# Layer 0 of a four-layer vision kernel: band loads of four image columns in place of eight

**Trace summary.** The page is one execution under the profiler, slowest core; times in us unless marked ns, Lnnn a source line. Parts: engine busy times, 40 slices in busy tenths (PEclk is TensorE's granted clock), DMA queues, the critical chain, the costliest instruction groups (busy, mean ns, idle before and its releaser), DMA issues. The chain is left out here.

```text
span 508.2 us, 7103 instructions; the slowest of 8 cores (502.2 to 508.2 us)
## 1 busy us (share of the span) xinstructions
PE 436.6 (86%) x2645; PEld 326.7 (64%) x2645; DVE 296.8 (58%) x608; ACT 185.8 (37%) x361; POOL 60.2 (12%) x44
## 2 busy tenths in 40 slices
PE   2779979799969659789989999799979998879983
PEld 1367757577667544344968776577669996759551
DVE  3894888867875739174232514654213422997797
ACT  4456306232432032114511103423402230796395
POOL 7410054000000000007210000030000000120011
PEclk9879979989999888999957989899989999999998
DMA  8600000624080956127790070013457832000002
GB/s 239 211 2 0 1 1 1 169 78 118 16 226 12 262 129 146 37 75 205 197 342 39 1 190 0 1 64 163 194 123 161 156 86 70 0 2 1 1 14 82
DMA packets 33433, 48.47 MB, mean 95 GB/s; under 512 B 5528, under 2 KB 29048, under 8 KB 32696
## 3 DMA queue, kind: packets, MB, share of 16 engines
q1 hardware_dynamic: 32376, 46.78, 33.1%
q10 hardware_dynamic: 1024, 1.25, 0.8%
HBM read 30.03 MB, written 17.99 MB: 94 GB/s over the span
## 5 line engine op out<-in xcount | busy, mean ns | idle before, releaser
L532 PE MATMUL psum<-stream_high,wconv_high 128*98 128x392 f32 (+1 forms) x184 | 64.3, 349 | 18.1 <-DVE stream_low L766 18.1
L162 PE MATMUL psum<-small_consts 128*128 128x320 f32 x186 | 61.4, 478 | 12.6 <-DMA small_consts<-small_in 10.1
L532 PE MATMUL psum<-stream_high,wconv_low 128*98 128x392 f32 (+1 forms) x184 | 62.6, 340 | 0.0
L532 PE MATMUL psum<-stream_low,wconv_high 128*98 128x392 f32 (+1 forms) x184 | 62.6, 340 | 0.0
L162 PEld LDWEIGHTS psum<-small_consts 128*128 128x128 f32 x186 | 37.1, 209 | 29.4 <-DMA small_consts<-small_in 10.1
L532 PEld LDWEIGHTS psum<-stream_high,wconv_high 128*98 128x98 f32 x184 | 32.7, 178 | 28.1 <-DVE stream_low L766 21.6
L573 PE MATMUL psum<-band,vt 112*32 112x336 f32 (+6 forms) x312 | 41.1, 650 | 10.8 <-DMA band<-image 10.8
L573 PEld LDWEIGHTS psum<-band,vt 112*32 112x32 f32 x312 | 21.5, 132 | 30.2 <-issue 27.3
L532 PEld LDWEIGHTS psum<-stream_low,wconv_high 128*98 128x98 f32 x184 | 32.8, 178 | 3.1
L532 PEld LDWEIGHTS psum<-stream_high,wconv_low 128*98 128x98 f32 x184 | 32.6, 177 | 3.4
L1895 POOL CAST hq<-act 128x448 fp8e5<-128x448 f16 x14 | 10.1, 721 | 156.7 <-DVE act L2099 126.1
(11 more groups left out here) (291 smaller groups left out, 840.6 us busy)
## 6 DMA issues: line engine op xcount, KB each, us to landing
band<-image SPq DMA_DIRECT2D x30, 224.0 KB, 3.9
image<-prob SPq DMA_DIRECT2D x12, 392.0 KB, 4.5
turn<-rowf SPq DMA_DIRECT2D x6, 768.0 KB, 3.3
colin<-turn SPq DMA_DIRECT2D x12, 336.0 KB
m<-m_in SPq DMA_DIRECT2D x1, 3584.0 KB, 21.4
band<-image SPq DMA_DIRECT2D x12, 176.0 KB, 3.7
ma<-ma_in SPq DMA_DIRECT2D x1, 1624.0 KB, 24.3
band<-taps_in SPq DMA_DIRECT2D x1, 1372.0 KB, 12.2
```

The costliest lines, as they stand in the source:

```text
L162: nc.tensor.matmul(out[:, 0:WARM_COLS], s.k["ident"][:, :], s.small_consts[:, 0:WARM_COLS], start=True, stop=True)
L532: last = nc.tensor.matmul(ps(key)[0:2 * TAPS, 0:2 * pairs * QV], wconv[w][:, first:first + 2 * TAPS], rows if pairs == QC else rows[:, :, ...
```

**Starting point.**

- time, median of 3 runs: 513.61 us (512.96 to 515.76)
- span of the profiled execution: 508.2 us, slowest of 8 cores (502.2 to 508.2 us)
- busy: PE / DVE / ACT / POOL: 436.6 / 296.8 / 185.8 / 60.2 us
- idle of PE just before L573, ended by DMA band<-image: 10.8 us in 3 waits
- first and last gather matmul (L573): 112.6 to 212.8 us
- clears of `image` (L452): 14 issues, 3.53 to 13.6 us
- stores `image<-prob` (L471): 12 issues, from 90.2 to 192.1 us
- loads `band<-image` (L484): 42 issues, from 94.9 to 201.3 us
- queue of all these transfers: q1, 46.78 MB, 33.1% of 16 engines' span

**Task.**

```python
def _L0_conv_ref(x, w_qkv, b_qkv, w_dm, b_dm, bias_table, w_proj, b_proj):
    # NUM_HEADS = 3, WIN = 7, PAD = 3, hd = 32
    qkv = jnp.einsum('oc,bchw->bohw', w_qkv, x) + b_qkv[None, :, None, None]
    ...
    qk = jnp.concatenate([(q * scale).reshape(B * nh, hd, H, W), k.reshape(B * nh, hd, H, W)], axis=1)
    attn = jax.lax.conv_general_dilated(qk, w_dm, ..., padding=[(PAD, PAD), (PAD, PAD)]) + b_dm[...]
    attn = attn.reshape(B, nh, WIN * WIN, H, W) + bias_table.T.reshape(1, nh, WIN * WIN, 1, 1)
    attn = jax.nn.softmax(attn, axis=2)
    v_pad = jnp.pad(v, ((0, 0), (0, 0), (0, 0), (PAD, PAD), (PAD, PAD)))
    vw = jnp.stack([v_pad[..., i // WIN:i // WIN + H, i % WIN:i % WIN + W] for i in range(WIN * WIN)], axis=3)
    out = jnp.sum(vw * attn[:, :, None], axis=3).reshape(B, C, H, W)
    return jnp.einsum('oc,bchw->bohw', w_proj, out) + b_proj[None, :, None, None]
```

**Patch.** A load of the band now takes four input columns (8 partitions) and up to ten output columns, where it took eight (16 partitions) and up to fourteen. `NXB` goes from 7 to 14, so that a piece takes 14 loads. From the same constants follow `XW`, the clears at the start (`2 * (XB - 1)`: 6 in place of 14), the order in which the pixels of two rows lie on the partitions (`by_column`, a copy on ScalarE), and the width of a row of `image` (62 columns in place of 64).

```diff
-XB = 8
+XB = 4
 NXB = W // XB
 XW = XB + 2 * PAD
-IMG_COLS = W + XB
+IMG_COLS = W + max(XB, 2 * PAD)
 IMG_ROW = IMG_COLS * RUN
 IMG_STEP = 2 * IMG_ROW + RUN
 IMG_FIRST = 2 * PAD * IMG_ROW + PAD * RUN
```

**Predicted.** SyncE's serial issuing was taken to bound layer 0's last three pieces: 0 + 1.0 + 1.8 us, plus perhaps 0.2 for clock and stores, sum +3.0 us. Forecast 516.6 us, range 511.5 to 519.5 us.

**Outcome.** Change in run time: +1.4%.

The changed kernel took 521.47 us (median) against 513.34 us. The ratio is 1.0137, with a 95% interval of 1.0076 to 1.0199, so about 7 us slower (the ratio leaves out one execution in which one die ran at a lower clock; the median of 521.47 us has it in). Measured once more later, beside other runs of the kernel before, it was 1.0219 (1.0166 to 1.0272), about 11 us slower. The forecast was slower by 3.0 us: the direction came, the size did not.

A forecast was written before the change was run, and what follows sets the result against it.

The forecast's parts named there:

- The chain: Layer 0's band loads: first three pieces have slack; last three run serially, taking 10.4, 9.4 and 8.6 us before.
- From transfer to issuing as the limit: Band loads: before, 375 GB/s asked against 171 transferred; after, 80 KB each 0.61 us asks 131 GB/s, so issuing limits.
- The length of one issue: SyncE's band loads: 0.61 us each, so the last load of a piece is issued 13 x 0.61 = 7.9 us after the first.
- the 10.4 us of the sum: One changed piece, first issue to gather: 7.9 us until the last issue plus some 2.5 us landing.
- The landing after the last issue: End of a band piece: the last load lands some 2.5 us after its issue; a larger one took 2.8 us at shortest.
- The fourth piece: First of layer 0's last three pieces: 10.4 us before and after, so a loss of 0.
- The bytes: Each band piece in layer 0: cut from 1,472 to 1,072 KB through fewer overlapping columns.
- The clears at the start: Image clears at kernel start: 14 drop to 6, but nothing waits for them for many microseconds.
- The rival: SyncE's band loads: half the rows issue in 0.43 us, piece lands at 8.2 us, about 510.5 us; faster by over 0.5%: 0.14.

**Why the prediction had the direction and missed the size.**

The main cause of the measured loss is that one engine, SyncE, issues fourteen loads one after another where it issued seven, and that each of these issues is longer, 0.70 us (9.75 us / 14) in place of 0.61 (4.28 us / 7), because a load fills 8 partitions in place of 16. The last load of a piece is therefore issued 9.05 us after the first (13 x 0.70), later than the whole of the last piece had taken before (8.8 us, median over the eight cores). A piece is timed here from the issue of its first load to the first matmul of its gather, in the profiled execution. While the loads are issued the eight cores move 110 to 120 GB/s, which is 80 KB each 0.70 us (117 GB/s).

Point by point:

- **The chain.** The prediction said that the first three pieces have slack and the last three lie in series. Right: at the fourth piece the two kernels are level (164.3 and 163.9 us), and the next layer starts 9.4 us later (220.9 and 230.3 us), close to the sum of what the three pieces grew, 3.4 + 2.8 + 3.1 = 9.3 us.
- **From transfer to issuing as the limit.** Right, and shown: fourteen loads of 16 partitions with the old bytes made the kernel 1.45% slower (0.9 to 2.0), and when ScalarE issued half of the same loads the difference was gone (ratio 1.0006, 0.9972 to 1.0039). The rates it set side by side were weak, though. 171 GB/s is the average over a whole piece, waiting for the first bytes included, while 237 and 245 GB/s came in the middle of one; and its 375 GB/s counts a KB as 1,024 bytes, its 171 and 131 as 1,000 (in the first count they are 175 and 134). For the changed kernel either comparison says issuing.
- **The length of one issue. This is the step that failed.** The prediction took 0.61 us, measured on loads of 16 partitions, as the issue of a load of 8 partitions (13 issues, 7.9 us), and named a risk only on the short side. It is 0.70 us, 1.1 us more for a piece. With 16 partitions and one of the two blocks of rows of each for a load, the issue stayed at 0.61 us (8.52 us / 14; 0.62 over the eight cores) and the piece took 10.5 us, near the 10.4 us of the sum; with 8 partitions and seven-kilobyte rows it was 0.70 us again. These two runs have the same number of rows and bytes in a load, and the loads of 8 partitions took 0.70 us at five and at seven kilobytes. So it goes by the partitions, not by the rows or bytes.
- **The landing after the last issue.** 2.5 us in the prediction, 2.8 us in the trace (the fourteenth issue ends at 205.84 + 9.75 = 215.6 us and began 0.7 us earlier; the gather starts at 217.7 us).
- **The fourth piece.** The prediction gave it no loss: 10.4 us before and after. Its 10.4 us was one core's; the median over the cores is 9.8 us before and 13.3 us after. Of the 3.4 us (unrounded medians), 2.0 (11.8 - 9.8) bring it to the length that fourteen issues give the other pieces. For the other 1.4 us the loads of late weights (1,154 KB) and the stores of the next piece, which are issued right behind the band's last loads, are a guess. In the trace of the changed kernel the last issue starts at 174.9 us (165.41 + 10.15 - 0.7) and the gather only at 179.7 us, 4.8 us later, against 2.8 us in the last piece. That these transfers are the reason wasn't tried. The prediction named the stores and allowed 0.2 us for them and a lower clock together.
- **The sum of the misses.** The three pieces grew by 9.3 us where 10.4 us each gave 2.8: 3.3 us of the difference of 6.5 is the longer issue, 0.8 the landing, 1.4 the fourth piece, and 0.7 that the core it read needed 28.4 us for them before and the median core 27.7. The rest is rounding.
- **The bytes.** The cut from 1,472 to 1,072 KB is worth something, as it assumed: 0.8 to 1.0 us a piece at fourteen loads (with the new layout in it), and 2.0 us a piece when the loads stay seven (1,024 KB, ratio 0.9926, 0.9891 to 0.9962). It is overrun by the cost of the form it came in.
- **The clears at the start.** Six in place of fourteen changed nothing that shows, as said: the two kernels are level at the fourth piece, and fourteen loads with the old clears lose the same way.
- **The rival.** Its issue of 0.43 us, with a time of 510.5 us, did not come: no issue of a load of 8 partitions was below 0.65 us. (Its 8.2 us for a piece is 5.6 + 2.5 = 8.1.)

The cost splits, over the last three pieces together, into 5.2 us for fourteen issues in place of seven (1.9 + 1.5 + 1.8 us), 6.9 us for 8 partitions in place of 16 at unchanged bytes (2.4 + 2.3 + 2.3), and -2.8 us for the bytes and the new layout. Of the 2.3 us that 8 partitions cost in the last piece, 1.0 is the longer issue (13 x 0.08) and 1.2 a later landing, 3.7 us after the start of the last issue in place of 2.5.

Why 8 partitions cost more is seen in the DMA share, the mean busy share of the core's 16 DMA engines. With two issuing engines and loads of 8 partitions it did not pass 0.51 in any stretch of 2 us of the last piece, on any core, at up to 205 GB/s, and a piece took 9.3 us with 1,072 KB. With two issuing engines and loads of 16 partitions it reached 1.06 on one core, at 255 GB/s, and 0.79 to 1.04 on the others, and a piece took 8.6 us with 1,472 KB. The Trainium skill, in "DMA: Bandwidth & Descriptors", section "Why a DMA increments its semaphore by 16 and not by 1", says that a DMA issued by SyncE or ScalarE runs on the largest number of engines, up to 16, that divides the slowest dimension of both sides. Both traces agree: 0.48 of the engines for 8 rows of partitions, about all for 16. The same section says that the issuing sequencer itself writes the increments of the engines left out. By the Trainium skill, "Perfetto Trace Analysis", section "DMA Instruction — HWDGE (DVE, Sync)", this happens before the end that the profile shows for the issue; this agrees with 655 ns for 8 partitions and 574 to 593 ns for 16, though no run here separates these writes from the rest of an issue.

The loss of the whole kernel (7 us in the first measurement, 11 us in the second) spreads around the 9.4 us of layer 0. The next layer's time goes by its granted clock, which differs by core and execution: for the same instructions it took 112.0 us at 0.94 of full clock and 118.0 us at 0.88, while the layers after it took 167 to 170 us in both kernels. That this accounts for the whole spread is not shown, as only one execution of each measurement has a trace.

**What to carry to other kernels.**

Before cutting a load into smaller ones, divide its bytes by the issue time and compare with the rate in the middle of a piece, not with its average. Below it, the engine that issues is the new limit, and the last issue (number less one, times the length of one) is a floor under the whole. Here 245 GB/s came in the middle of a piece. Seven large loads asked for some 370 GB/s, and fewer bytes helped. Fourteen of 112 KB and 16 partitions asked for 185 and got 172 to 192. Beside 171, the average of a piece, they look harmless, but they made the last piece 1.8 us longer.

Measure the length of an issue on a load of the same partitions, and fill 16 partitions rather than 8: the same bytes in the same number of loads took 12.8 us at 8 partitions and 10.5 us at 16. Fewer bytes in the same number of loads, or a second engine for the issues, are ways to get the gain; the first gave 0.7% here (with part of the band left out), the second took back the loss with loads of 16 partitions, and only a part of it with loads of 8 (ratio 1.0122, 1.0083 to 1.0162).

**What the runs showed of the hardware that was not expected.**

- An issue is not cheaper for a smaller load: 655 ns for 8 partitions x 2 rows at 5 KB and at 7 KB, 577 or 592 ns (by the core) for 16 x 2 rows, 574 or 589 ns for 16 x 1 rows.
- Two engines issue at once and slow each other little with loads of 16 partitions: in the last piece SyncE's seven took 4.38 us and ScalarE's 4.25 us on one core, where half of the fourteen of SyncE alone is 4.26. With loads of 8 partitions SyncE's seven took 4.9 to 5.2 us there, where half of fourteen is 4.9.
- Loads of 8 partitions hold the DMA share at about half (0.51 at most in the last piece), even with a load issued every 0.35 us. The bytes aren't halved with it: 205 GB/s came at the most, against 245 GB/s in the kernel before.
